# Summing the gated output's squares in two single-pass matmuls, with GpSimd's remainder after level 5 and ScalarE's copies moved ahead

## The chip, the cores and the metric

The kernel runs on one core of a Trainium2 chip. The metric is device time in microseconds (us) of one launch.

## The reference, cut to what matters

```python
o = scan(step, S0, (q, k, v, g_eff, beta))        # gated delta rule, per head and token
y = o * silu(gate)
y = y * rsqrt(mean(y * y, -1) + 1e-5) * norm_w    # mean over the 128 channels of a head
x = x + y.reshape(B, T, H * DV) @ Wo
...                                               # second layer norm, mixture of experts
```

q and k come from a projection, a convolution of 4 taps, silu and an L2 norm. All values are float32, with B 4, T 1024, D 512 and 16 heads of 128 channels.

## The kernel before, in words

Three stages run one after the other. The first normalises x, transposes it and works out decays. The second, in which this change lies, works through 128 units: 16 heads by 8 chunks of 128 tokens, with the 4 batches side by side, so that most tiles are 128 partitions by 512 columns. The third is the output projection and the mixture of experts.

The second stage is a pipeline written out by hand. `walk` calls one `step` for each n on every engine; a step handles several units at once: the query and key projections of unit z = n + 1, convolution, silu and norms of a = n, the seven levels of pair products of m = n - 1, the triangular inverse and the right side of b = n - 2, the refinement of delta, the output and its squares of c = n - 3, and the store of e = n - 4. Each engine has its own list of calls in `step`, and runs it strictly in order; semaphores tie the lists together (`wait`, and `wait_apart`, which sets the wait as an instruction of its own). No planner is at work: the place of a call in the list is the schedule.

Names that the prediction uses:

- TensorE: `project(w, ks)` (L685) is a quarter of a projection, a float32 matmul of 512 columns. `level(l)` (L712) makes the pair products of level l; level l needs VectorE's `scale(l - 1)` and GpSimd's `scale_keys(l - 1)`. `inverse_z(l)` (L736) needs `T_inv`: for l = 1 from VectorE (`first_inverse`, L1007), for l from 2 from ScalarE (`take_t(l - 1)`, L1213). `inverse_xt(l)` (L754, L759) follows it. `sums(w)` (L773, L774) sums the squares of queries (0) and keys (1) over the partitions. `y_sums` (L867) does so for the gated output. `diagonal` (L697) starts VectorE's run through the levels.
- VectorE: `scale(l)` (L965) scales `KQ` by decays, both inputs in SBUF; `keep_pairs(l)` (L987, L998) reads PSUM; `convolve` (L950) adds one tap from `pre` to `conv`, both in SBUF; the 24-column copy is L937.
- ScalarE: silu of queries and keys (L1177), their squares (L1180), the copies `take_t` (L1213) and `take_x` (L1222), the output's squares (L1243), the gate (L1196).
- GpSimd: `scale_keys(u, odd, l)` (L1333, L1334, L1339) scales `KR`; `squares_left` is a multiplication (L1347) and a subtraction (L1351).

A float32 matmul stands in the trace as two MATMUL rows. One on `float32r` tiles stands as a single row; its inputs carry fewer bits. For queries and keys the kernel already splits the square: ScalarE writes it rounded to `squares`, GpSimd computes the full square and subtracts the rounded one into `squares_rest`, and TensorE adds both through `ones_r`. The output's square is a plain float32 tile, summed by one float32 matmul against `mean_ones` (1/128 in each place).

Of the kernel before, what the change touches and what calls it, by code (L numbers as in the profile page):

```python
# [20 lines left out]
P = 128  # L21
F32 = mybir.dt.float32
F32R = mybir.dt.float32r
I32 = mybir.dt.int32
U32 = mybir.dt.uint32
ALU = mybir.AluOpType
ACT = mybir.ActivationFunctionType
# [28 lines left out]
def wait_apart(eng, sem, value, passed):  # L56

    eng.wait_ge(sem, value)
    eng.sem_inc(passed, 1)
# [44 lines left out]
def attention(nc, ctx, env):  # L104
# [7 lines left out]
    bank, ident, ones, ln_eps = env["bank"], env["ident"], env["ones"], env["ln_eps"]  # L112

    def sb(name, shape, dt=F32):
        return ctx.enter_context(nc.sbuf_tensor(name, shape, dt))
# [4 lines left out]
    def signal(name, per):  # L120
        return Signal(sem(name), per)


    xT = sb("xT", [P, KC, J * UC])
    mean_ones = sb("mean_ones", [P, P])
    level_mask = sb("level_mask", [P, LEVELS, UC // 2])

    pairs_first = sb("pairs_first", [P, UC], F32R)
# [26 lines left out]
    with ExitStack() as c0:  # L155
# [95 lines left out]
        @block.gpsimd  # L251
        def _(pool):
            nc.gpsimd.memset(ident[:], 0.0).then_inc(pool_steps, 1)
            pool.wait_ge(pool_steps, 1)
            nc.gpsimd.affine_select(out=ident[:], in_=ident[:], compare_op=ALU.not_equal, fill=1.0, base=0,
                                    pattern=[[-1, P]], channel_multiplier=1).then_inc(pool_steps, 1)
            nc.gpsimd.memset(ones[:], 1.0)
            nc.gpsimd.memset(mean_ones[:], 1.0 / P)
            nc.gpsimd.memset(ln_eps[:], LN_EPS)
            nc.gpsimd.memset(l2_eps[:], L2_EPS)  # L260
            nc.gpsimd.memset(level_mask[:], GRAIN).then_inc(pool_steps, 1)
            nc.gpsimd.memset(all_pairs[:, 1], 0.0)
            nc.gpsimd.memset(state[:], 0.0)
            pool.wait_ge(pool_steps, 3)
            nc.gpsimd.tensor_copy(ident_r[:], ident[:])
            nc.gpsimd.tensor_copy(ones_r[:], ones[:])
            each = ident[:].unsqueeze(1).to_broadcast([P, B, P])
            nc.gpsimd.tensor_copy(ident_each[:].rearrange("p (b t) -> p b t", b=B), each)
            nc.gpsimd.tensor_scalar(all_pairs[:, 0].rearrange("p (b t) -> p b t", b=B), each, -1.0, None, ALU.mult)
            nc.gpsimd.tensor_scalar(pairs_first[:].rearrange("p (b t) -> p b t", b=B), each, 0.0, None, ALU.mult)  # L270

            for l in range(LEVELS):
                half, blocks = 1 << l, P >> (l + 1)
                for turned in range(2):
                    m = level_mask[:, l, turned * (UC // 4):(turned + 1) * (UC // 4)] \
                        .rearrange("p (b m s) -> p b m s", b=B // 2, m=blocks)
                    nc.gpsimd.affine_select(out=m, in_=m, compare_op=ALU.is_ge, fill=0.0, base=-half * turned,
                                            pattern=[[0, B // 2], [-2 * half, blocks], [0, half]],
                                            channel_multiplier=1).then_inc(pool_steps, 1)
                    pool.wait_ge(pool_steps, 4 + 4 * l + 2 * turned)  # L280
                    nc.gpsimd.affine_select(out=m, in_=m, compare_op=ALU.is_ge, fill=0.0, base=half * turned + half - 1,
                                            pattern=[[0, B // 2], [2 * half, blocks], [0, half]],
                                            channel_multiplier=-1).then_inc(pool_steps, 1)

            with pool.Fori(0, J) as j:
                pool.wait_ge(decay_ready, j + 1)
                for l in range(LEVELS):
                    if l > 0:
                        pool.wait_ge(products_ready, j * LEVELS + l)
                    (at, n), (to, _) = PRODUCTS[l:l + 2]  # L290
                    pair = decay[:, at:at + n].rearrange("p (m two) -> p m two", two=2)
                    nc.gpsimd.tensor_tensor(decay[:, to:to + n // 2], pair[:, :, 0], pair[:, :, 1],
                                            ALU.mult).then_inc(products_ready, 1)
# [179 lines left out]
    residual = U_r  # L473
    delta = sb("delta", [P, UC])
    yg = sb("yg", [P, UC])
    y_sq = sb("y_sq", [P, UC])
    y_rn = sb("y_rn", [P, UC])
    y_out = y_rn

# [56 lines left out]
    u_kept = signal("u_kept", 1)  # L536
    delta_ready = signal("delta_ready", 1)
    y_sq_ready = signal("y_sq_ready", 1)

    square_ready = signal("square_ready", 2)  # L540
    squares_rest_ready = signal("squares_rest_ready", 2)
# [2 lines left out]
    def wait(eng, sig, unit, k):  # L544
        eng.wait_ge(sig.sem, sig.at(unit, k))
# [105 lines left out]
    def _(pe):  # L651
        def step(s):
# [208 lines left out]
            def y_sums():  # L861
                if c is None:
                    return
                if a is not None:
                    wait(pe, sums_taken, a, 2)
                wait(pe, y_sq_ready, c, 1)
                nc.tensor.matmul(bank[2][:], mean_ones[:], y_sq[:], start=True, stop=True).then_inc(y_sums_done.sem, 1)  # L867

            correct_by_residual(0)
            project(2, (0, 1))  # L870
# [267 lines left out]
    def _(act):  # L1138
        def step(s):
# [27 lines left out]
                nc.scalar.activation(conv[:, w], pre[:, w, :, 0:P], ACT.Copy,  # L1167
                                     scale=taps[par][:, w, 0:1]).then_inc(tapped.sem, 1)

            def silu_squares(w):  # L1170
                if a is None:
                    return
                wait(act, qk_conv_steps, a, (w + 1) * (TAPS - 1))
                if w == 0 and m is not None:
                    wait(act, diag_done, m, 1)
                    wait(act, unit_ready, m, 1)
                nc.scalar.activation(silu[:, w], conv[:, w].rearrange("p b t -> p (b t)"),  # L1177
                                     ACT.Silu).then_inc(silu_ready.sem, 1)
                wait(act, silu_ready, a, w + 1)
                nc.scalar.activation(squares[:, w], silu[:, w], ACT.Square).then_inc(squares_ready.sem, 1)  # L1180

# [27 lines left out]
            def take_t(l):  # L1209
                if b is None:  # L1210
                    return
                wait(act, t_done, b, l + 1)
                nc.scalar.activation(all_sides(first_sides(T_inv, l, 0)),  # L1213
                                     bank[5][:, 0:UC // 2].rearrange("p (turned m s) -> p turned m s", turned=2, s=1 << l),
                                     ACT.Copy).then_inc(t_ready.sem, 1)

            def take_x(l):

                if b is None:
                    return  # L1220
                wait(act, x_done, b, l)
                nc.scalar.activation(all_sides(second_sides(X[b % 2], l, 0)),  # L1222
                                     bank[2][:, 0:UC // 2].rearrange("p (turned m s) -> p turned m s", turned=2, s=1 << l),
                                     ACT.Copy).then_inc(x_ready.sem, 1)
# [42 lines left out]
            def inverse_rms():  # L1267
                if c is None:
                    return
                if c >= 1:  # L1270
                    act.wait_ge(y_stored, 16 * c)
                wait(act, y_sums_done, c, 1)
                nc.scalar.activation(y_rn[:], bank[2][:], ACT.Ln, bias=ln_eps[:, 0:1]).then_inc(y_sums_free, 1)
                act.wait_ge(y_sums_free, c + 1)
                nc.scalar.activation(y_rn[:], y_rn[:], ACT.Exp, scale=-0.5).then_inc(y_rn_ready.sem, 1)

# [14 lines left out]
            take_x(2)  # L1291
            take_t(3)
            take_x(3)
            silu_squares(0)
            square_output()
            silu_gate()
            take_t(4)
            take_x(4)
            silu_squares(1)
            take_t(5)  # L1300
            take_x(5)
            take_right_side()
            take_x(6)
# [17 lines left out]
    def _(pool):  # L1321
# [20 lines left out]
        def squares_left(u, w):  # L1342

            if u is None:
# [6 lines left out]
            nc.gpsimd.tensor_tensor(squares_rest[:, w], conv[:, w].rearrange("p b t -> p (b t)"), squares[:, w],  # L1351
                                    ALU.subtract).then_inc(squares_rest_ready.sem, 1)

        def first_x(u, before):
            wait_apart(pool, pairs_ready.sem, pairs_ready.at(u, 2), pool_waits_passed)
            if before is not None:
                wait_apart(pool, correction_done.sem, correction_done.at(before, REFINEMENTS), pool_waits_passed)
            nc.gpsimd.tensor_tensor(X[u % 2][:], pairs_first[:], ident_each[:], ALU.add).then_inc(x1_ready.sem, 1)

        def step(s):  # L1360
            if s.m is None:
                squares_left(s.a, 0)
                squares_left(s.a, 1)
                return
            for l in range(LEVELS):
                if l >= LEVELS - 2:
                    squares_left(s.a, l - (LEVELS - 2))
                scale_keys(s.m, 1 - s.odd, l)
                if l == 1:
                    first_x(s.m, s.c)  # L1370

# [400 lines left out]
```

## Time and profile before

| | us |
|---|---|
| median of 3 runs | 5799.16 (5796.24 to 5802.64) |
| the profiled execution | 5794.63 |
| its span, first to last instruction | 5792.9 |
| TensorE matmuls busy | 5546.4 (96%) |
| VectorE busy | 4480.6 (77%) |
| ScalarE busy | 3000.7 (52%) |
| GpSimd busy | 1735.1 (30%) |

The stretch of the 128 units runs from 340 us to 4970 us (the first and the last `y_sums`) and repeats itself: one unit takes 36.79 us nearly every time, and from unit to unit its instructions start at the same distances within a few hundredths of a us. So one unit can be read for all. Busy shares are averages and a matmul's row includes its drain, so rows of consecutive matmuls overlap: what one costs is the distance from its start to the next one's start.

### The profile page before, as it was taken

What the parts mean: (1) busy time and instruction counts of PE and PEld (TensorE: products, weight loads), DVE (VectorE), ACT (ScalarE), POOL (GpSimd) and SP (SyncE); (2) the same over time, 40 slices, a digit from 0 to 9 for tenths busy, and PEclk for the clock granted to TensorE, in tenths of its full rate; (3) what the DMA queues carried; (4) which work ended last, traced back from release to release, by engine and by line L of the source; (5) the groups of instructions that cost most, each with busy time, mean ns of one, the idle gap of its engine ahead of it and who ended that gap; (6) DMA issues with size and microseconds to landing.
All of it is one profiled execution on the core that took longest, in us unless ns stands there. A gap on an engine that the chain in (4) does not pass through costs nothing. (4 is left out here: it accounts for less than half of the span.)

```text
span 5792.9 us, 89715 instructions
## 1 busy us (share of the span) xinstructions
PE 5546.4 (96%) x30136; PEld 3878.3 (67%) x30136; DVE 4480.6 (77%) x9483; ACT 3000.7 (52%) x5573; POOL 1735.1 (30%) x1766
## 2 busy tenths in 40 slices
PE   5599999999999999999999999999999999899999
PEld 2377777777777777777777777777777777444444
DVE  7688888888888888888888888888888888211110
ACT  3456666665556566666666666555656665201110
POOL 2233333333333333333333333333333333000000
PEclk8799999999999999999999999999999999999999
DMA  2101110101111111111111111111111110231221
GB/s 76 46 28 37 30 37 28 36 27 36 30 37 30 37 30 36 31 30 37 30 37 30 36 29 35 28 37 30 37 30 38 30 30 24 99 111 51 78 76 49
DMA packets 183711, 235.84 MB, mean 41 GB/s; under 512 B 25048, under 2 KB 128088, under 8 KB 179168
## 3 DMA queue, kind: packets, MB, share of 16 engines
q1 hardware_dynamic: 111072, 188.22, 10.8%
q10 hardware_dynamic: 72192, 41.95, 2.4%
q8 instruction: 245, 4.01, 0.3%
q14 instruction: 202, 1.65, 0.1%
HBM read 183.75 MB, written 46.38 MB: 40 GB/s over the span
## 5 line engine op out<-in xcount | busy, mean ns | idle before, releaser
L685 PE MATMUL bank<-xT,weights 128*128 128x512 f32 x4096 | 2125.4, 606 | 33.5 <-PEq L155 33.5
L1339 POOL TENSOR_TENSOR KR<-KR,decay_u 128x256 f32<-128x256 f32 x768 | 632.2, 823 | 1544.3 <-PE bank L712 1534.5
L712 PEld LDWEIGHTS bank<-KQ,KR 128*128 128x128 f32 x7168 | 906.3, 191 | 191.5 <-issue 180.9
L712 PE MATMUL bank<-KQ,KR 128*128 128x128 f32 x7168 | 960.7, 276 | 7.0 <-DVE KQ L965 6.1
L950 DVE SCALAR_TENSOR_TENSOR conv<-pre,taps,conv 128x512 f32<-128x512 f32 x1152 | 935.8, 812 | 17.2 <-ACT conv L1167 8.0
L965 DVE TENSOR_TENSOR KQ<-KQ,decay_u 128x512 f32<-128x512 f32 x896 | 788.9, 880 | 143.9 <-PE bank L712 143.0
L987 DVE COPY_PREDICATED all_pairs<-level_mask,bank 128x256 f32<-128x256 int32 x1792 | 822.6, 523 | 0.0
L685 PEld LDWEIGHTS bank<-xT,weights 128*128 128x128 f32 x4096 | 662.8, 191 | 186.3 <-issue 164.0
L736 PEld LDWEIGHTS bank<-T_inv,pairs 128*128 128x128 f32 x1536 | 270.4, 189 | 535.8 <-ACT T_inv L1213 290.4
L736 PE MATMUL bank<-T_inv,pairs 128*128 128x128 f32 x1536 | 495.4, 407 | 82.5 <-ACT T_inv L1213 81.9
L1213 ACT ACTIVATE T_inv<-bank 128x256 fp32r<-128x256 f32 x640 | 247.2, 386 | 601.7 <-PE bank L754 597.6
L1333 POOL TENSOR_TENSOR KR<-KR,decay_u 128x128 f32<-128x128 f32 x128 | 118.3, 924 | 1240.0 <-PE bank L712 1240.0
L1526 PE MATMUL bank<-wo,y_in 128*128 128x512 f32 x1024 | 446.5, 594 | 14.1 <-DMA wo<-in_L_attn_Wo 14.1
L1177 ACT ACTIVATE silu<-conv 128x512 f32<-128x512 f32 x256 | 161.6, 631 | 550.5 <-DVE conv L950 550.5
L754 PE MATMUL bank<-ZI,X 128*128 128x64 f32 x2560 | 425.8, 292 | 1.3 <-DVE ZI L1015 1.3
L1151 ACT ACTIVATE pre<-bank 128x512 f32<-128x512 f32 x384 | 227.6, 593 | 376.5 <-DVE y_rn L1064 291.1
L1351 POOL TENSOR_TENSOR squares_rest<-conv,squares 128x512 fp32r<-128x512 f32 x256 | 398.7, 1557 | 71.1 <-POOL conv L1347 71.1
L754 PEld LDWEIGHTS bank<-ZI,X 128*128 128x128 f32 x2560 | 346.9, 191 | 64.4 <-DVE ZI L1015 44.4
L998 DVE SCALAR_TENSOR_TENSOR pairs<-bank,level_mask 128x128 fp32r<-128x128 f32 x1536 | 371.6, 282 | 0.0
L1526 PEld LDWEIGHTS bank<-wo,y_in 128*128 128x128 f32 x1024 | 193.1, 191 | 248.7 <-issue 248.5
L1015 DVE TENSOR_TENSOR ZI<-bank,ident_each 128x256 fp32r<-128x256 f32 x768 | 320.4, 417 | 41.1 <-PE bank L736 40.5
L1347 POOL TENSOR_TENSOR conv<-silu 128x512 f32<-128x512 f32 x256 | 331.6, 1295 | 17.5 <-ACT silu L1177 17.5
(168 smaller groups left out, 9214.4 us busy)
## 6 DMA issues: line engine op xcount, KB each, us to landing
decay_u<-decay_scratch SPq DMA_DIRECT2D x128, 510.0 KB
beta_u<-beta_scratch SPq DMA_DIRECT2D x128, 256.0 KB
y_scratch<-y_rn ACTq DMA_DIRECT2D x128, 256.0 KB, 2.3
y_in<-y_scratch SPq DMA_DIRECT2D x32, 1024.0 KB, 4.8
xt<-in_L_attn_hidden_states SPq DMA_DIRECT2D x8, 1024.0 KB, 5.3
x_in<-in_L_attn_hidden_states SPq DMA_DIRECT2D x32, 256.0 KB, 5.1
out<-o_out ACTq DMA_DIRECT2D x32, 256.0 KB, 2.0
w<-in_L_ffn_W SPq DMA_DIRECT2D x8, 704.0 KB, 5.0
```

Of the source, the lines that this page charges most:

```text
L685: last = nc.tensor.matmul(bank[w % 2][:], weights[par][:, w, k, :], xT[:, k, u % J * UC:(u % J + 1) * UC], start=k == 0, stop=k == KC - 1)
L712: last = nc.tensor.matmul(to[:, :, i], KR[:, cols(i)], second if i < COUPLES else second[:, :, ::-1, ::-1], start=True, stop=True)
L736: last = nc.tensor.matmul(to, pairs[:, l - 1, cols(r)], first_sides(T_inv, l, r), start=True, stop=True)
L754: last = nc.tensor.matmul(bank[5][:, half_cols(i)], X[b % 2][:, cols(i)], halves(ZI[:, cols(i % COUPLES)], l, i // COUPLES), start=True, s ...
L950: nc.vector.scalar_tensor_tensor(conv[:, w], pre[:, w, :, t:t + P], taps[par][:, w, t:t + 1], conv[:, w], ALU.mult, ALU.add).then_inc(step ...
L965: nc.vector.tensor_tensor(second_halves, second_halves, pair[:, :, 0:1].unsqueeze(1).to_broadcast([P, 2, blocks, 1 << l]), ALU.mult).then_ ...
L987: nc.vector.copy_predicated(halves(all_pairs[:, :, at], l, 1 - turned), mask[:, turned].bitcast(I32).unsqueeze(1) .to_broadcast([P, 2, UC ...
L998: last = nc.vector.scalar_tensor_tensor(halves(to, l, 1 - turned), src[:, 0, turned], 1.0 / GRAIN, mask[:, turned], ALU.mult, ALU.mult)
L1339: nc.gpsimd.tensor_tensor(firsts, firsts, second.to_broadcast([P, 2, UC >> (l + 2), 1 << l]), ALU.mult).then_inc(keys_scaled.sem, 1)
L1347: nc.gpsimd.tensor_tensor(conv[:, w].rearrange("p b t -> p (b t)"), silu[:, w], silu[:, w], ALU.mult).then_inc(square_ready.sem, 1)
L1351: nc.gpsimd.tensor_tensor(squares_rest[:, w], conv[:, w].rearrange("p b t -> p (b t)"), squares[:, w], ALU.subtract).then_inc(squares_rest ...
L1526: last = nc.tensor.matmul(bank[j % 2][:], y_in[j % 2][:, h, :], wo[:, h, :], start=h == 0, stop=h == H - 1)
```

## The change

The output's square gets the same split as those of queries and keys. ScalarE's Square now writes a rounded `y_sq`; GpSimd multiplies `yg` by itself into `y_square` and subtracts `y_sq` into `y_sq_rest`; TensorE adds both through `ones_r` in two `float32r` matmuls. The factor 1/128 moves into the scale of ScalarE's Ln, and `mean_ones` goes. GpSimd's list is rearranged: the squares of queries and keys stand behind `scale_keys` of levels 3 and 4 (before: ahead of 5 and of 6), the output's behind level 5. ScalarE's list is rearranged: `take_t(4)` and `take_x(4)` stand ahead of the output's squares and the gate, and `take_t(5)` ahead of the keys' squares.

```diff
-                wait(pe, y_sq_ready, c, 1)
-                nc.tensor.matmul(bank[2][:], mean_ones[:], y_sq[:], start=True, stop=True).then_inc(y_sums_done.sem, 1)
+                wait(pe, y_rest_ready, c, 1)
+                nc.tensor.matmul(bank[2][:], ones_r[:], y_sq[:], start=True, stop=False)
+                nc.tensor.matmul(bank[2][:], ones_r[:], y_sq_rest[:], start=False, stop=True).then_inc(y_sums_done.sem, 1)
...
-                nc.scalar.activation(y_rn[:], bank[2][:], ACT.Ln, bias=ln_eps[:, 0:1]).then_inc(y_sums_free, 1)
+                nc.scalar.activation(y_rn[:], bank[2][:], ACT.Ln, bias=ln_eps[:, 0:1], scale=1.0 / P).then_inc(y_sums_free, 1)
...
-            silu_squares(0)
+            silu_keys_queries(0)
+            square(0)
+            take_t(4)
+            take_x(4)
             square_output()
             silu_gate()
-            take_t(4)
-            take_x(4)
-            silu_squares(1)
+            silu_keys_queries(1)
             take_t(5)
+            square(1)
             take_x(5)
...
+        def y_squares_left(u):
+
+            if u is None:
+                return
+            wait_apart(pool, yg_ready.sem, yg_ready.at(u, 1), pool_waits_passed)
+            nc.gpsimd.tensor_tensor(y_square[:], yg[:], yg[:], ALU.mult).then_inc(y_square_ready.sem, 1)
+            wait_apart(pool, y_square_ready.sem, y_square_ready.at(u, 1), pool_waits_passed)
+            wait_apart(pool, y_sq_ready.sem, y_sq_ready.at(u, 1), pool_waits_passed)
+            nc.gpsimd.tensor_tensor(y_sq_rest[:], y_square[:], y_sq[:], ALU.subtract).then_inc(y_rest_ready.sem, 1)
+
...
             for l in range(LEVELS):
-                if l >= LEVELS - 2:
-                    squares_left(s.a, l - (LEVELS - 2))
                 scale_keys(s.m, 1 - s.odd, l)
+                if l == 3 or l == 4:
+                    squares_left(s.a, l - 3)
+                if l == 5:
+                    y_squares_left(s.c)
                 if l == 1:
                     first_x(s.m, s.c)
```

GpSimd's list before, from the keys' scaling of level 3 (the one with shape 128x2x16x8) to that of level 6:

```order
L1339 TENSOR_TENSOR KR<-KR,decay_u 128x2x16x8
L1339 TENSOR_TENSOR KR<-KR,decay_u 128x2x8x16
L1347 TENSOR_TENSOR conv<-silu 128x512
L1351 TENSOR_TENSOR squares_rest<-conv,squares 128x512
L1339 TENSOR_TENSOR KR<-KR,decay_u 128x2x4x32
L1347 TENSOR_TENSOR conv<-silu 128x512
L1351 TENSOR_TENSOR squares_rest<-conv,squares 128x512
L1339 TENSOR_TENSOR KR<-KR,decay_u 128x2x2x64
```

The same stretch of GpSimd's list in the changed kernel, whose line numbers are others:

```order
L1348 TENSOR_TENSOR KR<-KR,decay_u 128x2x16x8
L1356 TENSOR_TENSOR conv<-silu 128x512
L1360 TENSOR_TENSOR squares_rest<-conv,squares 128x512
L1348 TENSOR_TENSOR KR<-KR,decay_u 128x2x8x16
L1356 TENSOR_TENSOR conv<-silu 128x512
L1360 TENSOR_TENSOR squares_rest<-conv,squares 128x512
L1348 TENSOR_TENSOR KR<-KR,decay_u 128x2x4x32
L1368 TENSOR_TENSOR y_square<-yg 128x512
L1371 TENSOR_TENSOR y_sq_rest<-y_square,y_sq 128x512
L1348 TENSOR_TENSOR KR<-KR,decay_u 128x2x2x64
```

Each pair of squares moved up by one scaling, and two instructions are new.

ScalarE's list before, from the queries' silu to `take_x(5)`:

```order
L1177 ACTIVATE silu<-conv 128x512
L1180 ACTIVATE squares<-silu 128x512
L1243 ACTIVATE y_sq<-yg 128x512
L1196 ACTIVATE gate<-bank,bg_col 128x512
L1213 ACTIVATE T_inv<-bank 128x2x8x16
L1222 ACTIVATE X<-bank 128x2x8x16
L1177 ACTIVATE silu<-conv 128x512
L1180 ACTIVATE squares<-silu 128x512
L1213 ACTIVATE T_inv<-bank 128x2x4x32
L1222 ACTIVATE X<-bank 128x2x4x32
```

And in the changed kernel:

```order
L1180 ACTIVATE silu<-conv 128x512
L1187 ACTIVATE squares<-silu 128x512
L1220 ACTIVATE T_inv<-bank 128x2x8x16
L1229 ACTIVATE X<-bank 128x2x8x16
L1250 ACTIVATE y_sq<-yg 128x512
L1203 ACTIVATE gate<-bank,bg_col 128x512
L1180 ACTIVATE silu<-conv 128x512
L1220 ACTIVATE T_inv<-bank 128x2x4x32
L1187 ACTIVATE squares<-silu 128x512
L1229 ACTIVATE X<-bank 128x2x4x32
```

The copy of `T_inv` for level 4 (128x2x8x16) passed two instructions, that for level 5 (128x2x4x32) one; the keys' silu stays ahead of it.

## Rows read from the trace of the kernel before

**Rows 1.** The page, busy time and share of the span by engine.

```profile
PE 5546.4 (96%) x30136; PEld 3878.3 (67%) x30136; DVE 4480.6 (77%) x9483; ACT 3000.7 (52%) x5573; POOL 1735.1 (30%) x1766
```

**Rows 2.** Timeline of TensorE: start us, duration us, instruction, count [idle before it, releaser].

```profile
2495.63 1.07 PE L685 MATMUL bank<-xT,weights 128*128 128x512 f32 x2
2497.09 0.44 PE L736 MATMUL bank<-T_inv,pairs 128*128 128x128 f32 x2 [0.39 <-ACT T_inv L1213]
2497.37 1.07 PE L685 MATMUL bank<-xT,weights 128*128 128x512 f32 x2
...
2499.79 1.07 PE L685 MATMUL bank<-xT,weights 128*128 128x512 f32 x2
2501.09 0.44 PE L736 MATMUL bank<-T_inv,pairs 128*128 128x128 f32 x2 [0.23 <-ACT T_inv L1213]
2501.37 0.62 PE L790 MATMUL bank<-ident,v_u 128*128 128x128 f32 x4
...
2507.36 1.05 PE L712 MATMUL bank<-KQ,KR 128*128 128x128 f32 x8
...
2524.48 1.07 PE L685 MATMUL bank<-xT,weights 128*128 128x512 f32 x2
...
2525.56 1.07 PE L685 MATMUL bank<-xT,weights 128*128 128x512 f32 x2
```

**Rows 3.** Timeline of TensorE and its weight loads, the end of the same unit and one row of the next.

```profile
2508.25 1.06 PE L825 MATMUL bank<-delta,pairs_scan 128*128 128x128 f32 x8
...
2509.61 1.02 PE L685 MATMUL bank<-xT,weights 128*128 128x512 f32 x2
...
2510.90 1.02 PE L867 MATMUL bank<-y_sq,mean_ones 128*128 128x512 f32 x2
2511.76 1.02 PE L685 MATMUL bank<-xT,weights 128*128 128x512 f32 x2
...
2515.68 0.19 PEld L736 LDWEIGHTS bank<-T_inv,pairs 128*128 128x128 f32 x1 [0.26 <-DVE T_inv L1007]
2516.30 1.04 PE L685 MATMUL bank<-xT,weights 128*128 128x512 f32 x2
...
2547.70 1.02 PE L867 MATMUL bank<-y_sq,mean_ones 128*128 128x512 f32 x2
```

**Rows 4.** Timeline of ScalarE, the same unit.

```profile
2499.47 0.63 ACT L1177 ACTIVATE silu<-conv 128x512 f32<-128x512 f32 x1 [2.16 <-DVE conv L950]
2500.14 0.63 ACT L1180 ACTIVATE squares<-silu 128x512 fp32r<-128x512 f32 x1
2500.67 0.37 ACT L1213 ACTIVATE T_inv<-bank 128x256 fp32r<-128x256 f32 x1
```

**Rows 5.** Timeline of VectorE, the same unit.

```profile
2495.45 1.10 DVE L965 TENSOR_TENSOR KQ<-KQ,decay_u 128x512 f32<-128x512 f32 x1
...
2497.91 1.53 DVE L950 SCALAR_TENSOR_TENSOR conv<-pre,taps,conv 128x512 f32<-128x512 f32 x2
...
2501.10 0.68 DVE L965 TENSOR_TENSOR KQ<-KQ,decay_u 128x512 f32<-128x512 f32 x1
...
2503.09 1.53 DVE L950 SCALAR_TENSOR_TENSOR conv<-pre,taps,conv 128x512 f32<-128x512 f32 x2
2504.53 1.11 DVE L965 TENSOR_TENSOR KQ<-KQ,decay_u 128x512 f32<-128x512 f32 x1
```

**Rows 6.** Timeline of GpSimd, the same unit.

```profile
2495.35 0.65 POOL L1339 TENSOR_TENSOR KR<-KR,decay_u 128x256 f32<-128x256 f32 x1 [3.69 <-PE bank L712]
...
2500.11 1.04 POOL L1347 TENSOR_TENSOR conv<-silu 128x512 f32<-128x512 f32 x1
2501.42 1.49 POOL L1351 TENSOR_TENSOR squares_rest<-conv,squares 128x512 fp32r<-128x512 f32 x1 [0.28 <-POOL conv L1347]
2503.96 1.13 POOL L1339 TENSOR_TENSOR KR<-KR,decay_u 128x256 f32<-128x256 f32 x1 [1.05 <-PE bank L712]
2505.06 1.48 POOL L1347 TENSOR_TENSOR conv<-silu 128x512 f32<-128x512 f32 x1
```

More of the change, by code:

```diff
@@ L124, in attention @@
     xT = sb("xT", [P, KC, J * UC])
-    mean_ones = sb("mean_ones", [P, P])
     level_mask = sb("level_mask", [P, LEVELS, UC // 2])
@@ L257, in _ @@
             nc.gpsimd.memset(ones[:], 1.0)
-            nc.gpsimd.memset(mean_ones[:], 1.0 / P)
             nc.gpsimd.memset(ln_eps[:], LN_EPS)
@@ L475, in attention @@
     yg = sb("yg", [P, UC])
-    y_sq = sb("y_sq", [P, UC])
+    y_square = sb("y_square", [P, UC])
+    y_sq = sb("y_sq", [P, UC], F32R)
+    y_sq_rest = sb("y_sq_rest", [P, UC], F32R)
     y_rn = sb("y_rn", [P, UC])
@@ L538, in attention @@
     y_sq_ready = signal("y_sq_ready", 1)
+    y_square_ready = signal("y_square_ready", 1)
+    y_rest_ready = signal("y_rest_ready", 1)
     square_ready = signal("square_ready", 2)
@@ L1168, in first_tap, with silu_keys_queries @@
                                      scale=taps[par][:, w, 0:1]).then_inc(tapped.sem, 1)
-            def silu_squares(w):
+            def silu_keys_queries(w):
                 if a is None:
@@ L1178, in silu_squares, with square @@
                                      ACT.Silu).then_inc(silu_ready.sem, 1)
+            def square(w):
+                if a is None:
+                    return
                 wait(act, silu_ready, a, w + 1)
@@ L1352, in squares_left @@
                                     ALU.subtract).then_inc(squares_rest_ready.sem, 1)
+        def y_squares_left(u):
+            if u is None:
+                return
+            wait_apart(pool, yg_ready.sem, yg_ready.at(u, 1), pool_waits_passed)
[3 more added lines that the diff above has]
+            nc.gpsimd.tensor_tensor(y_sq_rest[:], y_square[:], y_sq[:], ALU.subtract).then_inc(y_rest_ready.sem, 1)
         def first_x(u, before):
@@ L1363, in step @@
                 squares_left(s.a, 1)
+                y_squares_left(s.c)
                 return
             for l in range(LEVELS):
-                if l >= LEVELS - 2:
-                    squares_left(s.a, l - (LEVELS - 2))
                 scale_keys(s.m, 1 - s.odd, l)
+                if l == 3 or l == 4:
+                    squares_left(s.a, l - 3)
+                if l == 5:
+                    y_squares_left(s.c)
                 if l == 1:
```

## The prediction

> **What bounds the kernel now.** The page puts TensorE at 96% and VectorE at 77% of the span [rows 1], so TensorE comes first, but a share of 96% includes the drains of matmuls, and a change in ScalarE's or GpSimd's list acts only where TensorE waits. I therefore read the timeline of one unit of the middle stage, TensorE first, then the engines that it waits for.
>
> A unit takes 36.80 us (`y_sums` at 2510.90 and at 2547.70 [rows 3]), and there are 128 of them. TensorE stands still at two places in each. A quarter of a projection with an inverse step behind it takes 1.08 us where nothing is late (`inverse_z(3)`, 2524.48 to 2525.56). Around `inverse_z(5)` the same pair takes 1.74 (2495.63 to 2497.37), 0.66 more; around `inverse_z(6)` 1.58 (2499.79 to 2501.37), 0.50 more. Both wait for ScalarE's copy of `T_inv` [rows 2]. Together 1.16 us of a unit, some 145 us in all, against 0.39 and 0.23 that the rows call idle, since they count a drain as busy.
>
> A third place is nearly tight. `inverse_z(1)` loads its first weights at 2515.68, 0.26 us after the weight path was free, held by VectorE's `T_inv` [rows 3]. The projection ahead of it still streams then, so this costs TensorE next to nothing today, but it will as soon as TensorE comes earlier.
>
> VectorE runs without a pause from the diagonal to the last convolution step of level 5; its rows in the stretch that matters follow each other with no idle time [rows 5]. What matters most is how VectorE and GpSimd treat each other. Where both have inputs in SBUF, they take turns. GpSimd's scaling starts at 2503.96, inside VectorE's pair of convolution steps, which ends at 2504.62: it ends at 2505.09, 0.47 later and 1.13 us after its start, where it takes 0.65 alone. VectorE's scaling, started at 2504.53 meanwhile, ends at 2505.64, 0.55 after GpSimd's, and takes 1.11 in place of the 0.68 of 2501.10. GpSimd's multiplication, waiting since 2505.06, ends at 2506.54, 0.90 after VectorE's [rows 5, 6]. GpSimd's subtraction of 2501.42 starts while VectorE scales until 2501.78 and ends 1.13 later; the multiplication takes 0.14 more alone (1.04) than behind VectorE, so alone the subtraction should take 1.27 [rows 5, 6]. So: whoever waits when the other ends goes next, and the prices behind the other are 0.55 (VectorE), 0.47 (GpSimd's scaling), 0.90 (multiplication), 1.13 (subtraction). VectorE's operations on PSUM, L987, L998 and L1015, don't take part.
>
> The Trainium skill says the same of the ports (SBUF — State Buffer, Who interferes with whom): a VectorE instruction with two SBUF inputs and a GpSimd instruction that reads SBUF exclude each other for the whole instruction, and "Issue order, not op shape, decides who blocks." By that rule this change, which moves 2 GpSimd instructions beside critical VectorE ones and adds 2, costs VectorE time; without it, the first rival below would be the forecast.
>
> **The change, part by part.**
>
> *TensorE's sum.* The float32 matmul costs 2511.76 - 2510.90 = 0.86 us [rows 3]. A `float32r` pair exists for the keys: from 2508.25 to 2509.61 is 1.36, less eight rows of 0.11 (2507.36 to 2508.25, 0.89) makes 0.47 [rows 2, 3]. So 0.39 us less. But what follows reaches `inverse_z(1)` sooner, and its weights load no earlier than 2515.68 counted from the keys' sum. A held load needs 0.28 until the next projection starts (2497.09 to 2497.37, 2501.09 to 2501.37 [rows 2]), so that one starts at 2515.96 at the earliest in place of 2516.30: **0.34 us gained**, not 0.39. Leaving `mean_ones` out and the scale inside Ln cost nothing.
>
> *ScalarE's list.* `take_t(4)` now passes the output's squares and the gate. Its input is there when `inverse_xt(4)` ends, ahead of the projection of 2495.63, so it ends by about 2496.0, where it now lets the inverse's weights load at 2497.09 [rows 2], and `inverse_z(5)` can use them at 2496.4. The stall of 0.66 goes. The output's squares and the gate come 0.6 later and nobody waits for them: GpSimd needs the squares some 10 us later. `take_t(5)` passes the keys' squares, but stays behind the keys' silu, which waits for VectorE's second and third tap (the pair at 2497.91 [rows 4, 5]). With that date kept it would start 0.54 after the silu (as after the squares, 2500.14 to 2500.67), at 2500.01 in place of 2500.67. So the date of VectorE's pair now decides.
>
> *GpSimd's list, the queries' squares.* They now follow level 3. GpSimd's scaling ends at 2496.00, VectorE's, waiting, at 2496.55 [rows 5, 6]. The multiplication ends 0.90 later, 2497.45, and the subtraction starts 0.27 after that (the idle time between the two [rows 6]), at 2497.72. VectorE's convolution step starts at 2497.91, or 0.05 earlier, 2497.86, once `inverse_z(5)` is not late. GpSimd is ahead by 0.14. It holds VectorE until 2498.99; the step ends 0.55 later, 2499.54. GpSimd's scaling of level 4 comes at 2499.09 (its level is done earlier than before), waits, and ends 0.47 later, 2500.01; the second step ends at 2500.56. Before, the pair ended at 2499.44: **1.12 us later**. The silu starts at 2500.59, `take_t(5)` at 2501.13 in place of 2500.67: `inverse_z(6)` is **0.46 us later** than before, although TensorE was 0.66 ahead. The stalls are not removed but put together at one place, of 1.6 us.
>
> *GpSimd's list, the keys' and the output's squares.* The keys' multiplication comes at about 2501.4, before the 24-column copy, as now; VectorE's scaling of level 4 ends near 2503.07, the values' convolution starts near 2504.4. TensorE's level 5 is 0.46 to 0.5 late, so GpSimd's scaling of level 5 comes near 2504.45, just behind the convolution's first step, which ends near 2505.1. Then in turns: scaling 2505.6, second step 2506.1, the output's multiplication 2507.0, VectorE's scaling of level 5 2507.6, the output's subtraction 2508.7. That scaling ended at 2505.64: 1.9 us later. TensorE wants level 6 at 2507.36 + 0.46 = 2507.82; with weights loaded in 0.19 it can start at 2507.8. It just fits. The rest (the last scaling, GpSimd's level 6, the hats) keeps 0.3 us or more of room, `y_sums` itself finds its input two us early.
>
> *The new instructions.* GpSimd's 128 multiplications and 128 subtractions are not in the trace; between 1.04 and 1.48 and between 1.27 and 1.49 us each by the nearest rows [rows 6], 300 to 380 us of GpSimd's time, none of it on the path so long as level 6 just fits. Their cost to VectorE is bounded by 0 (nothing overlaps) and 0.9 us each; I take one place, the scaling of level 5, 0.5 us beyond what it waits today.
>
> *Sum.* +0.46 - 0.34 = +0.12 us a unit. About 124 intervals are full ones: +15 us. The profiled execution would go from 5794.6 to 5810, the median from 5799.2 to **5814 us**, slower by 0.26%.
>
> **Rivals.**
>
> *VectorE isn't held at the convolution (faster).* For it: the convolution's wait in this trace is seen behind short scalings, never behind a subtraction. Against it: every overlap in rows 5 and 6 fits turns. `take_t(5)` would start at 2500.01, `inverse_z(6)` 0.66 earlier, and with the 0.34 a unit shrinks by 1.0 us: 124 us, **5675 us**. Chance 0.10.
>
> *VectorE gets there first (slightly faster).* Decided by the 0.14 us between 2497.72 and 2497.86. Then the step ends at 2498.6, the subtraction 1.13 later, 2499.73, the second step at 2500.28; `take_t(5)` is only 0.18 late: -0.16 a unit, 20 us, **5779 us**. Against it: GpSimd's scaling of 2495.35 got its turn with a lead of 0.10 [rows 5, 6]. Chance 0.15.
>
> *GpSimd is first at the values' convolution (much slower).* Decided by less than 0.1 us near 2504.4. Then both steps and both output squares queue ahead of VectorE's scaling of level 5, two more turns, which ends near 2508.8, level 6 starts at about 2508.9 in place of 2507.82: +1.1 a unit on top of the 0.12, 151 us, **5950 us**. For it: the lead is thin, and both dates rest on sums of seven rows. Against it: in this unit VectorE, 0.1 ahead of GpSimd's scaling at 2503.96, went first. Chance 0.18.
>
> *The pieces cancel.* The stalls move and the mean stays within 10 us: 0.12.
>
> **How the numbers follow.** A measurement of this kernel can tell 0.2%, some 12 us, from no change. The forecast, 5802 to 5835 us with the bounds of its own terms (0.05 us of error at three places is 18 us), has 0.45, most of it beyond 12 us. Faster by over 0.2%: 0.10 + 0.15 and a little of the cancelling case, 0.26. Within: 0.17. Slower: 0.57. The range leaves out the unheld case, 0.10, and some ends: 5776 to 5955.
>
> **What would show it.** Right: `y_sums` at 0.47 us; no wait at `inverse_z(5)`, one of about 1.6 us at `inverse_z(6)`, released by `take_t`; the second convolution pair of keys lasting about 2.7 us in place of 1.53; VectorE's scaling of level 5 ending 1.9 later. Wrong: level 6 on TensorE waiting for VectorE's scaling (third rival), or the keys' pair unchanged at 1.53 (first).

## The result, and the profile after

| | before | changed |
|---|---|---|
| median, us | 5799.43 (4 runs, 5796.24 to 5802.64) | 5884.44 (4 runs, 5880.66 to 5893.50) |
| the profiled execution, us | 5794.63 | 5893.50 |
| its span, us | 5792.9 | 5891.8 |

The changed kernel is slower: ratio 1.0148, 95% interval 1.0135 to 1.0161, 85 us between the medians. The forecast was 5814 us in a range of 5776 to 5955. Direction and range held, and the size did not: 85 us in place of 15.

The page of the changed kernel, busy time by engine, beside [rows 1]:

```profile
PE 5532.0 (94%) x30136; PEld 3912.5 (66%) x30136; DVE 4703.0 (80%) x9483; ACT 2986.7 (51%) x5573; POOL 2092.8 (36%) x2021
```

TensorE is busy 14 us less, in an execution that is 99 us longer. VectorE, with the same 9483 instructions, is busy 222 us more: it is held, not given more to do.

**Where the time went.** From the first to the last `y_sums` (L869 now) the middle stage takes 4721.9 us, before 4628.6: 93.3 of the 99. Before, 120 of the 127 intervals between two `y_sums` last 36.8 us. Now 92 last 37.4 to 37.5, 17 last 36.9 to 37.1 and 11 last 38.6. So there are two things to explain: a usual unit that is 0.70 longer, and eleven units that are 1.1 longer again.

**The usual unit.** Timeline of TensorE in the changed kernel, beside [rows 2, 3]; columns as there:

```profile
2238.01 1.07 PE L687 MATMUL bank<-xT,weights 128*128 128x512 f32 x2
2238.52 0.74 PE L738 MATMUL bank<-T_inv,pairs 128*128 128x128 f32 x2
2239.09 1.07 PE L687 MATMUL bank<-xT,weights 128*128 128x512 f32 x2
...
2241.51 1.08 PE L687 MATMUL bank<-xT,weights 128*128 128x512 f32 x2
...
2243.94 0.44 PE L738 MATMUL bank<-T_inv,pairs 128*128 128x128 f32 x2 [1.35 <-ACT T_inv L1220]
2244.21 0.62 PE L792 MATMUL bank<-ident,v_u 128*128 128x128 f32 x4
...
2246.91 0.44 PE L761 MATMUL bank<-X,ZI 128*128 128x128 f32 x2 [0.23 <-DVE ZI L1018]
...
2253.86 0.60 PE L860 MATMUL bank<-ident,KR 128*128 128x128 f32 x4
2254.21 0.47 PE L869 MATMUL bank<-y_sq,ones_r 128*128 128x512 f32 x1
2254.53 0.39 PE L870 MATMUL bank<-y_sq_rest,ones_r 128*128 128x512 f32 x1
2254.76 1.02 PE L687 MATMUL bank<-xT,weights 128*128 128x512 f32 x2
...
2259.38 1.05 PE L687 MATMUL bank<-xT,weights 128*128 128x512 f32 x2
```

The first three rows are the pair around `inverse_z(5)`: 1.08 us from projection to projection, so its stall of 0.66 is gone. Around `inverse_z(6)` it is 2244.21 - 2241.51 = 2.70, a stall of 1.62 where there was one of 0.50: up by 1.12, against 0.66 won, a loss of 0.46. And a place that had no wait before has one: `inverse_xt(6)` (L761), held by `ZI`, which VectorE's `add_identity_to_z(6)` writes (L1018; L1015 before). The sum takes 2254.76 - 2254.21 = 0.55; from the transposes of `KR` (L860) ahead of it to the next projection it is 0.90, where the kernel before has 2511.76 - 2510.47 = 1.29 (row below), so 0.39 less work. To the projection behind `inverse_z(1)` it is 2259.38 - 2253.86 = 5.52; before, 2516.30 - 2510.47 = 5.83. 0.31 of the 0.39 is kept. Two more rows of TensorE in the kernel before, which the sums here and below use:

```profile
2503.53 0.42 PE L759 MATMUL bank<-X,ZI 128*128 128x128 f32 x2
...
2510.47 0.60 PE L858 MATMUL bank<-ident,KR 128*128 128x128 f32 x4
```

The timeline of VectorE in the same unit, beside [rows 5]:

```profile
2240.24 2.71 DVE L953 SCALAR_TENSOR_TENSOR conv<-pre,taps,conv 128x512 f32<-128x512 f32 x2
2242.87 1.11 DVE L1054 SCALAR_TENSOR_TENSOR state<-state,chunk_decay,bank 128x128 f32<-128x128 f32 x4
2243.91 0.96 DVE L940 COPY pre<-pre 128x24 f32<-128x24 f32 x1
...
2246.44 0.41 DVE L1018 TENSOR_TENSOR ZI<-bank,ident_each 128x256 fp32r<-128x256 f32 x1
2246.77 1.77 DVE L953 SCALAR_TENSOR_TENSOR conv<-pre,taps,conv 128x512 f32<-128x512 f32 x2
2248.46 1.52 DVE L968 TENSOR_TENSOR KQ<-KQ,decay_u 128x512 f32<-128x512 f32 x1
```

And of GpSimd, beside [rows 6]:

```profile
2238.34 1.49 POOL L1356 TENSOR_TENSOR conv<-silu 128x512 f32<-128x512 f32 x1
2240.10 1.27 POOL L1360 TENSOR_TENSOR squares_rest<-conv,squares 128x512 fp32r<-128x512 f32 x1 [0.27 <-POOL conv L1356]
2241.33 1.07 POOL L1348 TENSOR_TENSOR KR<-KR,decay_u 128x256 f32<-128x256 f32 x1
2243.79 1.04 POOL L1356 TENSOR_TENSOR conv<-silu 128x512 f32<-128x512 f32 x1 [1.39 <-ACT silu L1180]
...
2246.85 1.13 POOL L1348 TENSOR_TENSOR KR<-KR,decay_u 128x256 f32<-128x256 f32 x1 [0.26 <-PE bank L714]
2247.95 1.48 POOL L1368 TENSOR_TENSOR y_square<-yg 128x512 f32<-128x512 f32 x1
```

Read the two together. The queries' subtraction starts at 2240.10, 0.14 ahead of VectorE's first convolution step of 2240.24, and the pair takes 2.71 us where it took 1.53. The subtraction ends at 2241.37, GpSimd's scaling of level 4 (2241.33) takes its turn next and ends at 2242.40, and the pair ends 0.55 behind that. So the 1.18 us are the subtraction's turn and the scaling's together. Behind the pair come the state's update, the 24-column copy L940, which ends 0.04 us behind a GpSimd multiplication (the keys', of 2243.79) and takes 0.96 (before it ran beside the queries' multiplication of 2500.11 [rows 6], ended 0.03 behind it and took 0.79), the scaling of level 4, `keep_pairs(4)` and only then `ZI`, at 2246.44. From the end of the pair (2242.95) to the end of `ZI` (2246.85) it is 3.90; before, 3.73. At the values' convolution VectorE is first by 0.08 (2246.77 against 2246.85). Both leads repeat from unit to unit: 0.14 or 0.15 at the keys' pair in over 120 units of this trace, 0.08 to 0.13 at the values' convolution.

**The sum of the unit.** +1.12 - 0.66 = +0.46 at the copies of `T_inv`. From `inverse_z(6)` to `inverse_xt(6)` it is 2246.91 - 2243.94 = 2.97, before 2.44 (2501.09 to 2503.53): +0.53. The sum gives back 0.31. Together +0.68, against 0.70 measured.

The 0.53 can be taken apart. Before, `ZI` ended at 2503.17 (row below), and TensorE can start 0.06 after its end (2246.85 to 2246.91 above), at 2503.23, where it came at 2503.53: 0.30 of room. Now VectorE is 1.12 later by the pair and 0.17 by the rest, 1.29, TensorE only 0.46: 0.83 behind, less 0.30 of room, is 0.53. VectorE's timeline in the kernel before:

```profile
2500.39 0.79 DVE L937 COPY pre<-pre 128x24 f32<-128x24 f32 x1
...
2502.76 0.41 DVE L1015 TENSOR_TENSOR ZI<-bank,ident_each 128x256 fp32r<-128x256 f32 x1
```

**The eleven long units.** In each of them TensorE's granted clock stands at half for 3.4 us, from 0.27 to 0.46 us behind the end of the wait at `inverse_z(6)` on. Two such stretches and one of a usual unit, same length (columns: stretch, its length, busy time and count of PE, PEld, DVE, ACT, POOL, granted clock as a share of full speed, DMA share, GB/s):

```profile
1755.20:1758.60 3.40, 3.40 (x18) 3.40 (x18) 3.36 (x9) 1.06 (x4) 2.11 (x2) 0.51 0.20 37
2581.30:2584.70 3.40, 3.40 (x19) 3.40 (x18) 3.36 (x8) 1.04 (x4) 1.98 (x2) 0.50 0.02 5
2243.00:2246.40 3.40, 2.46 (x22) 2.46 (x22) 3.40 (x10) 2.31 (x6) 2.34 (x2) 1.00 0.02 5
```

0.50 is the 1.2 GHz level, 1.00 the 2.4 GHz one. The kernel before has no such stretch between 340 and 4880 us. A unit with one lasts 38.58 in place of 37.50, so the eleven cost 12 us. Units and drops together: 92 intervals times 0.70 is 64, 11 times 1.78 is 20, and the rest comes from the 17 shorter ones and from the pipeline's filling.

### The profile page after: what moved, and what is told of

Read it like the earlier page. It is cut to its first block and busy times, and to the rows that moved or that the text cites. A ratio compares the mean times of both kernels' runs of the same rounds, so it can differ in the third digit from the quotient of the medians.

```text
span 5891.8 us, 90354 instructions
## 1 busy us (share of the span) xinstructions
PE 5532.0 (94%) x30136; PEld 3912.5 (66%) x30136; DVE 4703.0 (80%) x9483; ACT 2986.7 (51%) x5573; POOL 2092.8 (36%) x2021
## 5 line engine op out<-in xcount | busy, mean ns | idle before, releaser
L953 DVE SCALAR_TENSOR_TENSOR conv<-pre,taps,conv 128x512 f32<-128x512 f32 x1152 | 1114.6, 968 | 17.5 <-ACT conv L1170 8.3
L1348 POOL TENSOR_TENSOR KR<-KR,decay_u 128x256 f32<-128x256 f32 x768 | 685.7, 893 | 1116.0 <-PE bank L714 1115.6
L968 DVE TENSOR_TENSOR KQ<-KQ,decay_u 128x512 f32<-128x512 f32 x896 | 834.3, 931 | 41.8 <-PE bank L714 29.7
L1360 POOL TENSOR_TENSOR squares_rest<-conv,squares 128x512 fp32r<-128x512 f32 x256 | 351.1, 1371 | 71.4 <-POOL conv L1356 71.4
L761 PE MATMUL bank<-X,ZI 128*128 128x128 f32 x1536 | 328.9, 297 | 22.2 <-DVE ZI L1018 22.2
```

The lines of the kernel that those rows point to most:

```text
L761: last = nc.tensor.matmul(to, ZI[:, cols(r)], second_sides(X[b % 2], l, r), start=True, stop=True)
L953: nc.vector.scalar_tensor_tensor(conv[:, w], pre[:, w, :, t:t + P], taps[par][:, w, t:t + 1], conv[:, w], ALU.mult, ALU.add).then_inc(step ...
L968: nc.vector.tensor_tensor(second_halves, second_halves, pair[:, :, 0:1].unsqueeze(1).to_broadcast([P, 2, blocks, 1 << l]), ALU.mult).then_ ...
L1348: nc.gpsimd.tensor_tensor(firsts, firsts, second.to_broadcast([P, 2, UC >> (l + 2), 1 << l]), ALU.mult).then_inc(keys_scaled.sem, 1)
```

## The experiments

Ratios are to the kernel before, timed beside each; "the unit" is the usual distance between two `y_sums`, 36.80 before and 37.50 in the changed kernel.

**e1_scalar_order: the kernel before with ScalarE's new list alone.** The edit is the part of the change that concerns ScalarE's list (`silu_squares` split in two, the copies ahead); GpSimd's list and the sum stay.

> The kernel before with ScalarE's new order alone (GpSimd's list and the float32 sum as before). Theory (the loss comes from GpSimd's queries' squares behind level 3, which hold VectorE's convolution through the shared port; ScalarE's order by itself is a gain): inverse_z(5) no longer waits (0.66 us a unit), take_t(5) starts 0.66 us earlier, and then inverse_xt(6) meets VectorE's add_identity_to_z(6), which keeps its date, so only some 0.3 us of a unit is gained: 36.47 us a unit, about 5760 us. Rival (the order itself harms, by the later gate and squares): 5800 us or more.

5724.86 us against 5801.52, ratio 0.9868 (0.9852 to 0.9885); unit 36.23. ScalarE's order is a gain by itself, and a larger one than expected: 0.57 a unit. TensorE's timeline says how it is made up:

```profile
2101.03 1.07 PE L685 MATMUL bank<-xT,weights 128*128 128x512 f32 x2
...
2103.45 1.07 PE L685 MATMUL bank<-xT,weights 128*128 128x512 f32 x2
2104.69 0.44 PE L736 MATMUL bank<-T_inv,pairs 128*128 128x128 f32 x2 [0.16 <-ACT T_inv L1217]
2104.97 0.63 PE L790 MATMUL bank<-ident,v_u 128*128 128x128 f32 x4
...
2107.26 0.44 PE L759 MATMUL bank<-X,ZI 128*128 128x128 f32 x2
```

The stall of 0.66 at `inverse_z(5)` is gone; the one at `inverse_z(6)` is 1.52 - 1.08 = 0.44, not more than before (0.50), since the copy passed the keys' squares; and `inverse_xt(6)` comes 2.57 behind `inverse_z(6)` in place of 2.44, `ZI` being just in time no longer. 0.66 + 0.06 - 0.13 = 0.59. Here already `ZI` is a limit; e4 below moves it and gains.

**e2_no_split: the changed kernel with the old sum.**

```diff
-                nc.tensor.matmul(bank[2][:], ones_r[:], y_sq[:], start=True, stop=False)
-                nc.tensor.matmul(bank[2][:], ones_r[:], y_sq_rest[:], start=False, stop=True).then_inc(y_sums_done.sem, 1)
+                nc.tensor.matmul(bank[2][:], mean_ones[:], y_sq[:], start=True, stop=True).then_inc(y_sums_done.sem, 1)
...
-                if l == 5:
-                    y_squares_left(s.c)
```

> The changed kernel with the output's sum as before (one float32 matmul on mean_ones, no GpSimd work for it), both lists kept in the new order. Theory: VectorE's convolution is still held behind level 3, TensorE pays 0.3 us more in each unit: slower than the changed kernel, about 5920 us. Rival (GpSimd's two added instructions are what costs): back to 5800 us or less.

5922.14 us, ratio 1.0208 (1.019 to 1.0225); unit 37.80. The split is worth 0.30 a unit even here, about the 0.31 that TensorE's rows give, so the two new GpSimd instructions cost nothing that shows where they stand. Without the split the two new lists lose 121 us by themselves, and ScalarE's alone is a gain (e1): the loss comes with GpSimd's.

**e5_query_rest_out: the changed kernel without GpSimd's subtraction for the queries.** It leaves the queries' remainder out of their sum, so its output is not the right one; TensorE adds the rounded squares twice in its place and has the same work.

```diff
-                nc.tensor.matmul(bank[2][:], ones_r[:], squares_rest[:, which, :], start=False,
+                nc.tensor.matmul(bank[2][:], ones_r[:], (squares_rest if which else squares)[:, which, :], start=False,
...
             wait_apart(pool, squares_ready.sem, squares_ready.at(u, w + 1), pool_waits_passed)
+            if w == 0:
+                pool.sem_inc(squares_rest_ready.sem, 1)
+                return
             nc.gpsimd.tensor_tensor(squares_rest[:, w], conv[:, w].rearrange("p b t -> p (b t)"), squares[:, w],
```

> The changed kernel without GpSimd's subtraction for the queries (squares_rest of the queries is left out; TensorE adds the rounded squares twice in its place, so it does the same work). Theory: VectorE's convolution of the keys starts on time, its pair ends 0.95 us earlier, take_t(5) and add_identity_to_z(6) with it, and TensorE's long wait and its drops to the lower clock go: about 36.5 us a unit, 5755 to 5775 us. Rival (the loss sits with the output's squares behind level 5, or is spread over all of GpSimd's work in proportion, 1.2 of 12.9 us): 5860 us or more.

5727.19 us against 5800.38, ratio 0.9877 (0.986 to 0.9893); unit 36.32. VectorE's timeline:

```profile
2102.22 1.52 DVE L953 SCALAR_TENSOR_TENSOR conv<-pre,taps,conv 128x512 f32<-128x512 f32 x2
```

One GpSimd instruction less, with the multiplication ahead of it still in place, and the pair is back at 1.52 and the unit 1.18 shorter: the subtraction beside the pair holds VectorE, and that hold costs more than the whole loss of the change.

The unit is still 0.09 longer than e1's, though it has the split, worth 0.30. The rest of GpSimd's new list costs that 0.4. Timelines of VectorE, GpSimd and TensorE in e5:

```profile
2104.69 0.97 DVE L940 COPY pre<-pre 128x24 f32<-128x24 f32 x1
2104.59 1.04 POOL L1356 TENSOR_TENSOR conv<-silu 128x512 f32<-128x512 f32 x1 [0.35 <-ACT silu L1180]
2103.49 1.07 PE L687 MATMUL bank<-xT,weights 128*128 128x512 f32 x2
2104.73 0.44 PE L738 MATMUL bank<-T_inv,pairs 128*128 128x128 f32 x2 [0.17 <-ACT T_inv L1220]
...
2107.70 0.44 PE L761 MATMUL bank<-X,ZI 128*128 128x128 f32 x2 [0.23 <-DVE ZI L1018]
```

And of VectorE and GpSimd in e1:

```profile
2104.65 0.57 DVE L937 COPY pre<-pre 128x24 f32<-128x24 f32 x1
2104.15 1.03 POOL L1353 TENSOR_TENSOR conv<-silu 128x512 f32<-128x512 f32 x1
```

The keys' multiplication waits for the silu and starts at 2104.59, where in e1 the queries', which needs no wait, starts at 2104.15. The copy ends 0.03 or 0.04 behind either, so in e5 it takes 0.40 longer, and `ZI` with it: `inverse_xt(6)` comes 2.97 behind `inverse_z(6)`, 0.40 more than e1's 2.57.

**e3_identity_early and e10: the place of `ZI`.** In both `add_identity_to_z(6)` stands ahead of `keep_pairs(4)` in VectorE's list.

```diff
             scale(4)
+            add_identity_to_z(6)
             keep_pairs(4)
-            add_identity_to_z(6)
```

> The changed kernel with VectorE's add_identity_to_z(6) ahead of keep_pairs(4). Theory (inverse_xt(6) waits 0.53 us a unit for that addition, which stands behind the held convolution): this wait goes, 37.0 us a unit, about 5820 us. Rival (level 6 waits for VectorE's scaling of level 5 anyway): no change, 5884 us.

5848.81 us, ratio 1.0081 (1.0064 to 1.0098); unit 37.01, as the theory has it, and `inverse_xt(6)` waits no more. TensorE's timeline:

```profile
2152.84 0.44 PE L738 MATMUL bank<-T_inv,pairs 128*128 128x128 f32 x2 [1.35 <-ACT T_inv L1220]
...
2155.34 0.42 PE L761 MATMUL bank<-X,ZI 128*128 128x128 f32 x2
```

2.50 between the two in place of 2.97. The time is 29 us above the expected 5820. This kernel has 17 drops of the clock, and its units with one last 38.6, 1.6 more: 27 us of the 29.

**e9_after_t5_first: the changed kernel with `take_t(5)` ahead of the keys' silu.**

```diff
-            silu_keys_queries(1)
             take_t(5)
+            silu_keys_queries(1)
             square(1)
```

> The changed kernel with take_t(5) ahead of the keys' silu on ScalarE, so that inverse_z(6) no longer waits for the held convolution. Theory (VectorE's chain behind the held convolution is what binds, and inverse_xt(6) waits for its add_identity_to_z(6) whatever inverse_z(6) does): the long wait of 1.35 us only moves to inverse_xt(6), 37.5 us a unit, 5870 to 5885 us, the lower figure if the drops to the lower clock go with it. Rival (the silu's place ahead of take_t(5) is what binds, as the prediction had it): 0.46 us a unit back, 5825 us or less.

5869.19 us against 5801.22, ratio 1.0119 (1.0102 to 1.0136); unit 37.50, unchanged. TensorE's timeline:

```profile
2159.20 1.07 PE L687 MATMUL bank<-xT,weights 128*128 128x512 f32 x2
2159.71 0.73 PE L738 MATMUL bank<-T_inv,pairs 128*128 128x128 f32 x2
2161.82 0.63 PE L792 MATMUL bank<-ident,v_u 128*128 128x128 f32 x4 [1.37 <-DVE state L1054]
...
2164.59 0.44 PE L761 MATMUL bank<-X,ZI 128*128 128x128 f32 x2 [0.23 <-DVE ZI L1018]
```

The same stall stands one call further on, released by the state's update, which VectorE runs behind the same pair. So ScalarE's list was only the messenger: VectorE's delay reaches TensorE by three ways, `T_inv`, the state and `ZI`. What is gone is the drops of the clock: none in this trace until the last units, and the time is 15 us below the changed kernel's, at the same unit. (The two intervals, 1.0102 to 1.0136 and 1.0135 to 1.0161, touch, so the 15 us by themselves are thin; the traces' units carry the point.)

**e10_after_t5_identity: both moves.**

> The same with add_identity_to_z(6) ahead of keep_pairs(4) as well. Theory: then level 5 and that addition wait for VectorE's scaling of level 4, behind the held convolution: 36.9 to 37.0 us a unit, 5815 to 5840 us, about the third experiment's. Rival (nothing of VectorE's binds any more): 36.0 us, 5710 us.

5814.12 us (10 runs), ratio 1.0022 (1.0013 to 1.0032); unit 37.00, no drops until the last units. That is the forecast's time for the change: what it reckoned is the change without the two things that it left out, `ZI` and the clock (the place of `take_t(5)` moves no unit, as e9 shows). The +0.20 a unit left over is not the predicted +0.12, but near it; that the times agree to the microsecond is luck.

**e4_scalar_order_identity and e6_take_t5_first: the same two moves on e1.**

> The kernel before with ScalarE's new order and add_identity_to_z(6) ahead of keep_pairs(4). Theory: the cap of the first experiment moves on; inverse_xt(6) comes 0.66 us earlier, then the keys' sum and the transposes begin to wait for GpSimd (subtraction and scaling of level 6, which keep their dates), so 0.4 to 0.6 us a unit: 5725 to 5750 us. Rival (no further gain over the order alone): 5760 us.

> The fourth experiment's kernel with take_t(5) ahead of the keys' silu on ScalarE. Theory: the last wait at inverse_z(6), 0.44 us a unit, goes, less 0.1 that level 5 or level 6 then waits for VectorE: 35.75 us a unit, 5665 to 5680 us. Rival (VectorE bounds the unit already): 5707 us.

e4: 5707.53 us, ratio 0.9838 (0.9822 to 0.9855), unit 36.07. e6: 5690.85, ratio 0.9812 (0.9796 to 0.9829), unit 35.99. The first did better than expected. The second missed its expectation by 11 us and gave 17 over the first: behind `T_inv` stands the state, for which TensorE waits in e6 too (the same wait of 0.19 as in e8 below).

**e7_split_placed and e8_all: the split with its GpSimd work elsewhere.** In e7 the squares of queries and keys go back to their old places; the output's multiplication stands behind level 3 and its subtraction behind level 6. e8 adds the moves of e3 and e9.

```diff
             for l in range(LEVELS):
+                if l >= LEVELS - 2:
+                    squares_left(s.a, l - (LEVELS - 2))
                 scale_keys(s.m, 1 - s.odd, l)
-                if l == 3 or l == 4:
-                    squares_left(s.a, l - 3)
-                if l == 5:
-                    y_squares_left(s.c)
+                if l == 3:
+                    y_squares_full(s.c)
+                if l == 6:
+                    y_squares_left(s.c)
```

> The changed kernel with GpSimd's squares of queries and keys back in their old places, and the output's multiplication behind level 3, its subtraction behind level 6. Theory: the multiplication ends 0.4 us before VectorE's convolution of the keys starts, the subtraction lies where VectorE reads PSUM, so nothing critical is held, and the sum's saving adds to the first experiment's: 35.9 us a unit, 5685 to 5700 us. Rival (any further GpSimd work costs VectorE about as much as it lasts, or y_sums now waits for the late subtraction): 5725 us or more.

> The seventh experiment's kernel with add_identity_to_z(6) ahead of keep_pairs(4) and take_t(5) ahead of the keys' silu. Theory: the gains add, down to TensorE's own work and VectorE's chain: 35.4 us a unit, 5625 to 5650 us. Rival (VectorE's chain bounds it): as the sixth, 5675 us.

e7: 5701.51 us, ratio 0.9834 (0.9817 to 0.985), unit 36.01, 23 us under e1 and not the 38 that the split gave between e2 and the changed kernel: the subtraction is now a little late. Timelines of GpSimd and TensorE in e7:

```profile
2090.48 1.49 POOL L1368 TENSOR_TENSOR y_square<-yg 128x512 f32<-128x512 f32 x1
2093.38 1.01 POOL L1348 TENSOR_TENSOR KR<-KR,decay_u 128x256 f32<-128x256 f32 x1 [1.42 <-PE bank L714]
...
2103.55 1.27 POOL L1376 TENSOR_TENSOR y_sq_rest<-y_square,y_sq 128x512 fp32r<-128x512 f32 x1
```

```profile
2104.44 0.60 PE L860 MATMUL bank<-ident,KR 128*128 128x128 f32 x4
2104.97 0.47 PE L869 MATMUL bank<-y_sq,ones_r 128*128 128x512 f32 x1
```

The sum starts 0.53 behind the transposes where it starts 0.35 behind them in the changed kernel, so it waits 0.18. That leaves 0.21 of the 0.39, and the unit is 0.22 shorter than e1's. The multiplication takes the slot that GpSimd has idle behind level 3 (1.42 us of idle time still follow it), and neither new instruction lies beside the keys' pair.

e8: **5672.51 us** (5669.83 to 5673.5), ratio 0.9781 (0.9765 to 0.9797), unit 35.77. It is the fastest version here, 128 us under the kernel before, with the change's split and ScalarE's order in it, but not its GpSimd order. It missed its expectation of 5625 to 5650, and its time is the rival's. TensorE still waits at two places of its unit:

```profile
2119.93 0.63 PE L792 MATMUL bank<-ident,v_u 128*128 128x128 f32 x4 [0.19 <-DVE state L1054]
...
2129.04 0.60 PE L860 MATMUL bank<-ident,KR 128*128 128x128 f32 x4
2129.69 0.47 PE L869 MATMUL bank<-y_sq,ones_r 128*128 128x512 f32 x1
```

The first is VectorE's chain, as the rival has it. The second is not: the sum starts 0.65 behind the transposes, 0.30 later than in the changed kernel, and GpSimd's late subtraction ends at 2129.55 (2128.28 and 1.27), just ahead of it. So the split gives only 0.09 here, and a better place for that subtraction is left untried.

## Why the prediction was right in direction and wrong in size

- *The sum, 0.34 us.* Measured 0.31 at its place and 0.30 between e2 and the changed kernel. The work itself fell by 0.39 as predicted, and a part was lost at `inverse_z(1)`. The sign that was named, `y_sums` at 0.47 us to the next start, did not show: that distance is 0.55, and the other 0.08 came off the transposes ahead of it (0.35 in place of 0.43).
- *`inverse_z(5)`.* The stall of 0.66 went.
- *The hold of VectorE's pair.* Predicted at 1.12 later for want of 0.14 us of lead; the trace has a lead of 0.14 and a pair of 2.71 in place of 1.53. e5 shows the cause. The dates behind it hold too: with the projections of 2495.63 and 2238.01 laid together, the values' convolution starts at 2504.39 (predicted near 2504.4) and the scaling of level 5 ends at 2507.60 (2507.6). The Trainium skill's rule that the two engines exclude each other on such inputs, whichever was issued first going first (SBUF — State Buffer, Who interferes with whom), agrees with this case's rows: a subtraction of 1.27 us, ahead by 0.14, and the scaling that took its turn behind it made 1.18 of VectorE's time.
- *`inverse_z(6)`, +0.46.* Measured 1.62 of stall in place of 0.50, so +1.12 - 0.66 = +0.46. That it comes by ScalarE's list was the first of three ways only (e9), which the prediction did not see, and which changes nothing in the sum.
- *The step that failed: "The rest (the last scaling, GpSimd's level 6, the hats) keeps 0.3 us or more of room".* The list of what is late next left out `ZI`. It had 0.30 us of room, and VectorE lost 0.83 more than TensorE on the way to it: 1.12 by the pair, 0.17 by the longer copy, less the 0.46 that TensorE was late itself. That is +0.53 a unit, some 50 to 60 us, and the larger part of the miss; e3 and e10 take out 0.49 and 0.50 by moving this one instruction. The prediction's own dates held it: `ZI` stands right ahead of the convolution of 2504.4, and TensorE wanted it at 2503.53 + 0.46 = 2503.99. I had followed VectorE's lateness to the first consumer, `take_t(5)`, and to the last, level 6, and not to the one between.
- *Level 6 "just fits".* It did: from `inverse_xt(6)` to level 6 it is 3.84 us, before 3.83, though VectorE's scaling of level 5 takes 1.52 (1.11 before). It does not need the 0.53 that `ZI` makes TensorE later: in e3, without that wait, the same distance is 2159.16 - 2155.34 = 3.82. The third rival, at 5950, turned on less than 0.1 us at the values' convolution, and VectorE was ahead by 0.08, in e3, e5 and e9 as well.
- *The clock.* Not foreseen at all: 12 us in the profiled execution. With `ZI` it makes up nearly all of the miss of 70 us.
- *The first rival, 5675 us without the hold.* It would not have come out so either. e5 has no hold of the pair and runs at 5727. `inverse_z(6)` does come 0.72 us earlier there (the two stalls together are 0.44 in place of 1.16), and the sum gives its 0.31, but `inverse_xt(6)` then waits 0.53 for `ZI`. The 5673 of e8 is another kernel's, with GpSimd's order undone.

## What to carry to other kernels

When an engine's chain becomes late, list every consumer of it up to the end of the loop, each with its room and with how late the consumer itself has become; here the one in the middle cost more than the one that was reckoned. Place GpSimd's work so that its turn is over before the critical VectorE pair begins: one subtraction more ahead of that pair cost 1.18 us a unit, and the multiplication in the same slot without it nothing that shows in the pair. A reordering that bundles several changes should be tried in parts: ScalarE's new list was worth 77 us, the split 38, and GpSimd's new list lost more than both, some 200 us (e2 against e1).

## What the runs showed of the hardware

- TensorE's granted clock fell to 0.50 for stretches of 3.4 us in three kernels: 11 times in the changed one, 7 in e2, 17 in e3. All three have the wait of 1.35 us at `inverse_z(6)` in nearly every unit; ahead of the fall TensorE had been through such units one after the other, each of the 35 low stretches starts 0.27 to 0.49 us behind the end of such a wait, and in the low stretch TensorE is busy throughout. e9 and e10 have a wait of 1.37 us one row further on and no drop until the pipeline's last units; nor have the kernel before, e1 and e4 to e8, whose longest regular wait is 0.39. So the drops go with that wait; that it causes them, and why an equally long one at the next row goes without, is not shown.
- A 24-column copy on VectorE, one SBUF tile in and out, takes 0.57 us in e1, 0.79 in the kernel before and 0.96 in the changed one. In all three it starts beside a GpSimd multiplication and ends 0.03 or 0.04 us behind it: it waits for the other's end, however small it is itself. The few copies of this size with no GpSimd instruction beside them take 0.11 to 0.18.
- The turns were decided by recorded starts 0.14 and 0.08 us apart, and the same way from unit to unit.
